# An MoE layer's split rows: low halves transposed by TensorE instead of DMA

**Profile.** The page is one execution under the profiler, slowest core; times in us unless marked ns, Lnnn a source line. Parts: engine busy times, 40 slices in busy tenths (PEclk is TensorE's granted clock), DMA queues, the critical chain, the costliest instruction groups (busy, mean ns, idle before and its releaser), DMA issues.

```text
span 713.7 us, 12128 instructions
## 1 busy us (share of the span) xinstructions
PE 620.8 (87%) x3187; PEld 442.0 (62%) x3205; DVE 596.4 (84%) x925; ACT 269.0 (38%) x748; POOL 526.0 (74%) x450
## 2 busy tenths in 40 slices
PE   6999999999998998998976313999999999939994
PEld 4888888878886787886865201444444444418883
DVE  2799999999998998998999641998888888836994
ACT  2225254343533342523323311443444344313554
POOL 3787878769898998988995652776777667638671
PEclk9999999999999999999997656999999999978998
DMA  6320210203203113131145244788787878659952
GB/s 214 82 73 24 82 30 15 90 23 102 61 30 111 39 45 104 45 104 35 41 168 179 82 134 103 184 202 209 190 203 200 198 180 216 163 197 389 361 204 90
DMA packets 86927, 92.85 MB, mean 130 GB/s; under 512 B 45229, under 2 KB 69549, under 8 KB 85838
## 3 DMA queue, kind: packets, MB, share of 16 engines
q1 hardware_dynamic: 62734, 50.36, 24.9%
q0 software_dynamic: 8816, 27.21, 11.1%
q10 hardware_dynamic: 15312, 14.51, 8.4%
HBM read 49.50 MB, written 33.24 MB: 116 GB/s over the span
## 4 chain that ended last, share of the span: by engine, by line
POOL 29%; PE 29%; issue 26%; DVE 7%; DMA 5%; ACT 1%; SPq 1%; ACTq 1%; POOLq 1%; DVEq 0%
PE ps_s L506 12%; POOL sprod L863 10%; POOL routed_g L929 6%; POOL routed_x L816 4%; POOL w_raw L941 3%; POOL w_lo L877 3%; DVE ps_o L1113 2%; PE ps_kv L604 2%; PE ps_q L604 2%; PE ps_kv L553 2%; PE ps_q L541 2%; PE ps_s L604 2%; PE ps_t L604 2%; PE ps_p L604 1%; PE ps_y L604 1%
## 5 line engine op out<-in xcount | busy, mean ns | idle before, releaser
L863 POOL TENSOR_TENSOR sprod<-qt,kv 128x4096 f32<-128x4096 f32 (+1 forms) x32 | 222.3, 6948 | 32.6 <-ACT kv L706 26.8
L506 PE MATMUL ps_s<-sprod,eye 128*128 128x256 f32 x1024 | 234.7, 389 | 10.9 <-POOL sprod L863 10.9
L506 PEld LDWEIGHTS ps_s<-sprod,eye 128*128 128x128 f32 x1024 | 197.5, 195 | 45.0 <-POOL sprod L863 13.8
L1113 DVE TENSOR_REDUCE ps_o<-vprod 128x256 f32<-128x4096 f32 x32 | 141.3, 4416 | 0.0
L1056 DVE TENSOR_TENSOR vprod<-ps_p,kv 128x4096 f32<-128x4096 f32 x32 | 141.3, 4414 | 0.0
L929 POOL DMA_INDIRECT routed_g<-vprod,row_id x71 | 71.2, 1003 | 22.6 <-issue 12.5
L816 POOL DMA_INDIRECT routed_x<-x,posi x60 | 60.0, 1000 | 27.6 <-POOL x L833 12.6
L678 ACT COPY ot<-ps_t 128x256 f32<-128x256 f32 x32 | 11.9, 372 | 170.2 <-PE ps_t L525 135.3
L919 POOL TENSOR_TENSOR w_raw<-kv,w_raw 128x256 bf16<-128x256 f32 x47 | 33.4, 711 | 41.0 <-ACT w_raw L759 40.9
L941 POOL TENSOR_TENSOR w_raw<-sprod 128x512 f32<-128x512 f32 x32 | 39.9, 1268 | 7.2 <-DMA sprod<-routed_g 6.4
L604 PE MATMUL ps_kv<-w_hi,xtok 128*128 x94 | 25.1, 387 | 18.5 <-DMA xtok<-w_raw 18.4
(11 more groups left out here) (221 smaller groups left out, 1185.7 us busy)
## 6 DMA issues: line engine op xcount, KB each, us to landing
sprod<-routed_g SPq DMA_DIRECT2D x32, 512.0 KB, 7.1
w_raw<-in_w_dram SPq DMA_DIRECT2D x8, 1024.0 KB, 5.1
kv<-routed_x ACTq DMA_DIRECT2D x47, 129.0 KB, 2.7
xtok<-in_x_dram SPq DMA_DIRECT2D x32, 128.0 KB, 2.1
sprod<-in_b_dram SPq DMA_DIRECT2D x8, 512.0 KB, 5.6
out_dram<-vprod ACTq DMA_DIRECT2D x8, 512.0 KB, 3.5
xt<-in_xT_dram SPq DMA_DIRECT2D x31, 128.0 KB, 2.2
routed_x<-pad SPq DMA_DIRECT2D x11, 129.0 KB, 3.6
```

Of the source, the lines that this page charges most:

```text
L506: mm = pe.matmul(ps_s[:, 0:HG], eye[:], sprod[:, b, k], start=(k == 0), stop=(k == DH - 1))
L863: pool.tensor_tensor(sprod[:, b, d0:DH].rearrange("p d (h g) -> p d h g", h=H), qr, kr, ALU.mult).then_inc(sprod_ready, 1)
L1113: dve.tensor_reduce(osum, vprod[:], AX.X, ALU.add).then_inc(norm_step, 1)
```

**Old kernel.**

- median of three executions: 719.24 us
- profiled execution: its own time, its span: 715.5 us, 713.7 us
- busy share of the span: PE, DVE, POOL, ACT: 87%, 84%, 74%, 38%
- mean granted TensorE clock: 0.941 of full speed
- chain that ended last, by engine: POOL 29%, PE 29%, issue 26%, DVE 7%, DMA 5%

**Reference program.**

```python
x = layernorm(x + attention(x))      # 4096 tokens, D = 256, 16 heads, attention over the heads of a token
# mixture of experts: E = 8, top 2, H = 512
gate_scores = softmax(x @ Wg.T)
topk_val, topk_idx = top_k(gate_scores, 2)
topk_val = topk_val / (topk_val.sum(-1) + 1e-9)
comb = (one_hot(topk_idx, 8) * topk_val[..., None]).sum(-2)
for e in range(8):
    h = x @ W1[e].T + b1[e]          # 256 -> 1024
    a, b = split(h, 2)
    out = out + ((a * sigmoid(b)) @ Wo + bo) * comb[..., e:e+1]
x = layernorm(x + out)
```

**Modification.** The DMA transposes the high half alone and no longer waits for the low half. TensorE transposes the low half in two pieces of 128x128 into a PSUM bank (`ps_o`, unused in this stage, read as bf16), between the two halves of the matmuls of the block before; ScalarE copies them into `xts` at the head of its slot. A bf16 identity is made once.

```diff
+        eye_b = sb("eye_b", [P, P], BF16)
+        ps_xt = ps_o[:].bitcast(BF16)
 @block.sync, block_slot
                     sp.wait_ge(x_hi_done, b + 1)
-                    sp.wait_ge(x_lo_done, b + 1)
...
-                    sp.dma_start_transpose(xts[:, b % XS], xsplit[:, b % XS]).then_inc(xts_in[b % XS], 16)
+                    sp.dma_start_transpose(xts[:, b % XS, 0:NC], xsplit[:, b % XS, 0:D]).then_inc(xts_in[b % XS], 16)
 @block.tensor, block_slot
+                def transposes():
+                    b, jb, live, past = block_of(m, j, 3, steady)
+                    if live:
+                        pe.wait_ge(x_lo_done, b + 1)
+                        if past(1):
+                            pe.wait_ge(lo_copied, b)
+                        for c in range(NC):
+                            tr = pe.transpose(ps_xt[:, c * P:(c + 1) * P], xsplit[:, b % XS, D + c * P:D + (c + 1) * P], eye_b[:])
+                        tr.then_inc(lo_t, 1)
                 b, jb, live, past = block_of(m, j, 4, steady)
                 if live:
...
                     pe.wait_ge(xts_in[b % XS], 16 * (b // XS + 1))
+                    pe.wait_ge(lo_copied, b + 1)
...
                     for half in (1, 0):
+                        if half == 0:
+                            transposes()
...
+                else:
+                    transposes()
 @block.scalar
+            act.copy(eye_b[:], eye[:]).then_inc(eye_b_set, 1)
             act.wait_ge(table_step, TAB)
             def block_slot(m, j, steady):
+                b, jb, live, past = block_of(m, j, 3, steady)
+                if live:
+                    act.wait_ge(lo_t, b + 1)
+                    if past(XS):
+                        act.wait_ge(hidden_ready, 2 * (b - XS + 1))
+                    act.copy(xts[:, b % XS, NC:2 * NC].rearrange("p k n -> p (k n)"), ps_xt[:, 0:NC * P]).then_inc(lo_copied, 1)
 @block.gpsimd, block_slot
-                        pool.wait_ge(xts_in[b % XS], 16 * (b // XS))
+                        pool.wait_ge(lo_t, b - XS + 1)
```

More of the change, by code:

```diff
@@ L284, in postln_kernel @@
         meta_set = sem("meta_set")
+        lo_t, lo_copied, eye_b_set = sem("lo_t"), sem("lo_copied"), sem("eye_b_set")
         tab_mm = sem("tab_mm")
@@ L589, in _ @@
             pe.wait_ge(gexp_ready, len(GROUPS))
+            pe.wait_ge(eye_b_set, 1)
             def block_slot(m, j, steady):
+                def transposes():
[7 more added lines that the diff above has]
+                        tr.then_inc(lo_t, 1)
                 b, jb, live, past = block_of(m, j, 4, steady)
```

**After the run.** The kernel now needs 0.6% more time.

| | before | after |
|---|---|---|
| median of 20 executions | 716.44 us | 720.62 us |
| lowest, highest | 712.12, 719.36 us | 717.09, 723.95 us |
| ratio, 95% interval | | 1.006 (1.0044 to 1.0076) |
| profiled execution's span | 713.7 us | 716.4 us |
| first weight load of the expert stage | 439.33 us | 438.22 us |

The account below looks back on a forecast made before the run. The prediction took TensorE to bound the expert stage: 14 us more for transposes, less at most about 3 us of idle time and about 1 us at the start, stated as net +11 us on 719, so 730 us, between 721 and 741.

Parts of the forecast that it names:

- TensorE sets the pace, the DMA transpose hardly limits: Expert stage: TensorE needs 2.58 us a block, 183 us for 71 blocks; the DMA transpose runs ahead and seldom holds it.
- Two transposes cost two weight loads of 98 ns, 0.20 us a block, 14 us: TensorE, each block: a 98 ns load cannot hide behind a 54 ns transpose, so 14 us more on the path.
- A shorter transfer gives back at most about 3 us of idle time: TensorE's idle time over the expert stage: at most about 3 us regained, judged by three profiled stretches.
- The start gains about 1 us: Start of the expert stage: no longer waiting for the low half saves about 1 us.
- ScalarE and VectorE have room: Expert stage: ScalarE, busy 8.3 of 20 us, takes a 0.4 us copy a block; VectorE, 87% busy, absorbs the delay.
- The strongest way to end not slower: Expert stage: loads overlap fully, transposes cost 7.7 us, stalls return 4 us and the start 2 us: 721 us.
- Net +11 us, 730 us: Whole kernel: added transposes less regained idle time and earlier start, +11 us on 719, giving 730 us.

**Why the prediction missed.**

The main cause of the measured outcome: TensorE sets the pace of the expert stage, and two transposes of 128 columns add 0.113 us to each block's 2.59 us, 7.9 us in all; the halved DMA transfer gives back 4.0 us of TensorE's idle time, and the earlier start nothing. With the transposes put into the kernel alone it took 720.39 us against 714.59 (+5.7 us by the ratio); with the transfers alone halved and freed of the wait for the low half, whose product was left out, 711.09 us (-3.7 us).

- *TensorE sets the pace, the DMA transpose hardly limits.* Right. The changed kernel's TensorE is busy for 25.00 of 25 us, and a block of it takes 2.70 us in the chain of waits.
- *Two transposes cost two weight loads of 98 ns, 0.20 us a block, 14 us.* This is the step that failed. The prediction took the recorded duration of a load for the time in which TensorE can do nothing else. Making each transpose twice added 0.11 us a block again, and two more loads with only 16 columns each added 0.05 us for both. The cost was 0.113 us a block, 7.9 us. The clue stood in the trace of before: matmuls were recorded with 379 ns each and started every 215 ns, so a TensorE duration there is no pace.
- *A shorter transfer gives back at most about 3 us of idle time.* Too low: 4.0 us, from 4.2 to 0.2 us. The three stretches of the profile before, from which it was taken, have 1.31 us idle in 65 us, which over 183 us would have been 3.7 us. Only 2.7 us of the idle time are named as waits for the transfer. About 2.2 us of the 4.2 would have gone with the transposes alone, as a slower TensorE waits less for an unchanged transfer. That fits the parts measured alone, +5.7 and -3.7 us, which sum to 2.0 and not to 4.2 us: both claim the same idle time. The intervals of the ratios, 1 to 2 us wide on either side, would by themselves allow that gap. ScalarE's copy of the transposed half stands in neither of the two runs; it adds nothing in the stage, as TensorE waits for nothing there.
- *The start gains about 1 us.* The first matmul came 1.1 us earlier, but TensorE's clock rose later (in the stretch from 442 to 443 us it was 0.50 of full speed, where the kernel before had 0.80), and 1.3 us more went to TensorE at 1.2 GHz. Net nothing; with the smaller and earlier transfers alone the first load came 0.9 us earlier and the fourth group 0.5 us later, so the same was seen.
- *ScalarE and VectorE have room.* Right. The copy took 372 ns, VectorE waited 8.0 us in all for the sigmoid, and TensorE for nothing in the steady stage.
- *The strongest way to end not slower: transposes at 7.7 us in all, 4 us of stalls back, 2 us at the start, 721 us.* Its mechanism is, but for the start, what happened. That its 721 us lies so near the measured 720.62 us is luck: it was counted from 719.24 us, the median of three executions, where the kernel before stands at 716.44 us over 20, and the 2 us of the start did not come; the two errors cancel. It was set down as the rival because of the 98 ns; asking the trace whether one load's record overlaps the next matmul's could have made it the main case.
- *Net +11 us, 730 us.* The prediction's own terms, 14 less 3 less 1, give +10 us. Even +11 us on 716.44 would have been 727 us, still 7 too many, and 6 of these are the loads.

The waits of the changed kernel, 452 to 626 us (engine, line, waited for: us in total, times, longest), bear out that TensorE waits for no one, as none of them is a wait of PE:

```profile
ACT xtok L769 <- PE ps_o L604: 29.0, 60, 1.1
...
DVE vprod L1226 <- ACT vprod L795: 8.0, 36, 0.5
```

The Trainium skill, page "TensorE: Matmul & The Clock Gate", section "LDWEIGHTS (loading the stationary operand)", gives a load P/1.2 ns for P columns, by estimate 107 ns for 128. The trace's record of 98 ns is near that as a duration; in the pace at most 25 ns of it were seen. The same page's section "Back-to-back issue gap" has N/2.4 + 2.5 ns as the gap of matmuls at the full clock without the loads counted in, by estimate 56 ns for 128 columns, and that is what the runs show with a load for each. It has about 81 ns as sustained with loads, which they do not show: by that figure the 70 pairs would be 11.3 us, an estimate, where 7.9 us were measured.

**What to carry to other kernels.**

Cost a short matmul or transpose by the spacing of starts, never by the recorded duration of it or of its weight load; in this kernel it was 56 ns for 128 columns of bf16 with a new load each. Moving work from a transfer onto the engine that sets the pace pays at most the idle time which that engine has, and here 7.9 us of work bought 4.0 us. Two remedies for the same idle time do not add up, so measure each alone before adding their gains.

**What the runs showed of the hardware.**

- Weight loads of 128x128 bf16, each recorded with 98 ns, hid behind transposes of 56 ns (2.59 us a block without transposes, 2.70 with two, 2.82 with four), and with a matmul of 16 columns each they cost 25 ns apiece.
- In six kernels whose first weight load of the expert stage was at 438.22, 438.47, 438.50, 439.29, 439.33 and 439.68 us, the fourth group of matmuls began at 445.14, 445.27, 445.02, 445.45, 444.72 and 445.40 us: the earlier starts brought nothing forward (all but the second and the fifth had transposes ahead of it, 0.2 to 0.5 us at full clock). Each is one execution, and what sets the moment at which the clock rises was not tried.
- Halving what the DMA transposes took 18,176 packets off its queue (62,734 to 44,558), 256 a block, and cut the DMA share of the stage's first stretch from 0.88 to 0.62.
